# The 48-row chunk of the inner units in two products, and fp32 indices for GpSimd's table lookup

**Profiler page.** The page is one execution under the profiler, slowest core; times in us unless marked ns, Lnnn a source line. Parts: engine busy times, 40 slices in busy tenths (PEclk is TensorE's granted clock), DMA queues, the critical chain, the costliest instruction groups (busy, mean ns, idle before and its releaser), DMA issues.

```text
span 808.2 us, 16393 instructions
## 1 busy us (share of the span) xinstructions
PE 730.2 (90%) x6240; PEld 481.2 (60%) x6240; DVE 528.1 (65%) x646; ACT 431.4 (53%) x790; POOL 484.1 (60%) x180
## 2 busy tenths in 40 slices
PE   3999868988988988998998898898999999999998
PEld 3877735444444444444444444444469988998897
DVE  5666497777777777787787777787125554555353
ACT  2544403676676666677667677667942332224312
POOL 3431999999999999999999992000005320333030
PEclk9999955999999999999999999999999999999999
DMA  8999996146156256247336426610144255324500
GB/s 255 328 393 399 329 310 173 34 112 87 49 105 102 52 87 119 41 82 119 60 62 119 78 54 109 91 33 27 36 131 143 73 159 159 105 73 140 156 26 26
DMA packets 72014, 101.79 MB, mean 126 GB/s; under 512 B 24544, under 2 KB 47376, under 8 KB 71952
## 3 DMA queue, kind: packets, MB, share of 16 engines
q1 hardware_dynamic: 68784, 97.80, 47.3%
q10 hardware_dynamic: 3168, 3.15, 1.2%
HBM read 58.09 MB, written 42.21 MB: 124 GB/s over the span
## 4 chain that ended last, share of the span: by engine, by line
PE 71%; ACT 8%; DMA 7%; DVE 7%; SPq 3%; issue 2%; POOL 1%; DVEq 0%; ACTq 0%; POOLq 0%
PE ps L507 28%; PE ps L662 17%; PE ps L569 15%; ACT ering L805 7%; PE ps L555 5%; PE ps L580 5%; DVE mx L929 4%; DMA context<-ctx_sb 2%; DMA xin<-in_L_attn_x 2%; SPq L395 1%; DMA per_sum<-one_over_sums 1%; DMA kst<-qk_parts 1%; SPq L380 1%; DMA w_raw<-in_L_attn_Wo 1%; PE ps L516 1%
## 5 line engine op out<-in xcount | busy, mean ns | idle before, releaser
L929 DVE TENSOR_REDUCE mx<-ps 128x2 f32<-128x1024 f32 (+2 forms) x320 | 349.6, 1115 | 106.8 <-PE ps L555 61.8
L805 ACT ACTIVATE ering<-ps 128x512 f32<-128x512 f32 x576 | 307.0, 612 | 170.8 <-PE ps L555 136.5
L569 PE MATMUL ps<-kst,qst 48*128 48x512 f32 (+3 forms) x768 | 240.7, 424 | 55.0 <-ACT ering L805 30.7
L1043 POOL TENSOR_SCALAR lut_tmp<-idx,lut_b 128x1408 f32<-128x1408 int32 (+1 forms) x45 | 232.7, 5171 | 4.6
L569 PEld LDWEIGHTS ps<-kst,qst 48*128 48x128 f32 x768 | 115.9, 196 | 195.9 <-DVE mx L929 76.0
L580 PE MATMUL ps<-qst,kst 50*128 50x512 f32 (+3 forms) x768 | 222.8, 394 | 0.9 <-ACT ering L805 0.9
L662 PE MATMUL ps<-ering,vg 128*32 128x512 f32 (+3 forms) x1536 | 164.2, 515 | 1.0 <-ACT ctx_sb L811 0.5
L1045 POOL TENSOR_TENSOR wf<-wf,lut_tmp 128x1408 f32<-128x1408 f32 (+1 forms) x45 | 147.7, 3282 | 3.8
L580 PEld LDWEIGHTS ps<-qst,kst 50*128 50x128 f32 x768 | 113.1, 189 | 9.5 <-ACT ering L805 7.4
L1061 POOL TENSOR_TENSOR cx<-cx,per_sum 128x1024 f32<-128x1024 f32 x8 | 19.9, 2481 | 125.1 <-DMA per_sum<-one_over_sums 125.1
L823 ACT ACTIVATE gated<-ps 128x512 f32<-128x512 f32 (+1 forms) x48 | 28.7, 597 | 110.7 <-PE ps L507 110.7
(11 more groups left out here) (80 smaller groups left out, 927.7 us busy)
## 6 DMA issues: line engine op xcount, KB each, us to landing
qk_parts<-parts SPq DMA_DIRECT2D x32, 512.0 KB, 8.5
qst<-qk_parts SPq DMA_DIRECT2D x96, 128.0 KB, 4.6
kst<-qk_parts SPq DMA_DIRECT2D x96, 128.0 KB, 6.6
context<-ctx_sb SPq DMA_DIRECT2D x16, 512.0 KB, 5.9
xn_turned<-xth SPq DMA_DIRECT2D x8, 512.0 KB, 8.1
xn_turned<-xtl SPq DMA_DIRECT2D x8, 512.0 KB, 8.8
v_rows<-v_sb SPq DMA_DIRECT2D x8, 512.0 KB, 9.7
vg<-v_rows SPq DMA_DIRECT2D x32, 128.0 KB, 6.1
```

Of the source, the lines that this page charges most:

```text
L569: return nc.tensor.matmul(ps_m[i % MBANKS][:, p, o * w:(o + 1) * w], qst[r][rows, heads[o] // PAIR, qb * P:(qb + 1) * P], kst[r][rows, hea ...
L805: nc.scalar.activation(ering[:, u % ERING], unit_bank(r, g, u), ACT.Exp, scale=SCALE).then_inc(exp_done, 1)
L929: nc.vector.tensor_reduce(dst, ps_m[i % MBANKS][:, :, 0:n * w].rearrange("p e (h k) -> p e h k", k=w), AX.X, ALU.max).then_inc(reduced, 1)
L1043: then(nc.gpsimd.tensor_scalar(dst, idx[:, c0:c1], float(v), lut_b[:, v:v + 1], ALU.is_equal, ALU.mult))
```

**Old kernel.**

| | us |
|---|---|
| profiled execution, own time | 809.97 |
| its span | 808.2 |
| TensorE matmuls busy | 730.2 (90%) |
| TensorE weight loads busy | 481.2 (60%) |
| VectorE busy | 528.1 (65%) |
| ScalarE busy | 431.4 (53%) |
| GpSimd busy | 484.1 (60%) |
| GpSimd compare-and-multiply L1043, int32 in, 128x1408, x45 | 232.7, 5171 ns each |
| GpSimd add L1045, 128x1408, x45 | 147.7, 3282 ns each |
| PE's share of the chain that ended last | 71% |

**Computes.**

```python
x = L0_attn_x                                   # (4, 1024, 256) float32
xn = layernorm(x)
# attention: 16 heads of 16, causal softmax
q, k, v = (xn @ W for W in (Wq, Wk, Wv))
ctx = softmax(mask(q @ k.T) / sqrt(16)) @ v
# feed-forward: the weights are picked from a table of 16 values
w = lut[idx]                                    # gate, up: 688 x 256, down: 256 x 688
h = silu(xn @ w_gate.T) * (xn @ w_up.T)
out = x + (ctx @ Wo + bo) + h @ w_down.T
```

**Modification.** The low part of the 48-row chunk is now written into partitions 64 to 127 of the high tile, beside the high part in 0 to 63, and the down weights of this chunk stand in both halves, so that one product over 128 rows gives high by high plus low by high, and a second one over 64 rows gives high by low. The memsets that zeroed the padding go, with their semaphore. GpSimd first copies the indices in place from int32 to fp32 and compares those.

```diff
-        hid_lo = over_ring("hid_lo", [P, HT, TOK], F32R)
+        hid_lo = over_ring("hid_lo", [P, MT, TOK], F32R)
...
-            sp.dma_start(dn_idx[0:MR, MT], down_idx_t[MT * P:]).then_inc(idx_landed, 16)
+            for at in (0, HALF):
+                sp.dma_start(dn_idx[at:at + MR, MT], down_idx_t[MT * P:]).then_inc(idx_landed, 16)
...
+                        if kind == "hidden" and k == MT:
+                            nc.tensor.matmul(ps_y[b], hid_hi[:, MT, toks], dn_hi[:, MT], start=False, stop=False)
+                            mm = nc.tensor.matmul(ps_y[b], hid_hi[0:HALF, MT, toks], dn_lo[0:HALF, MT], start=False, stop=True)
+                            mm.then_inc(y_done, 1)
+                            continue
...
-                        mm = products(ps_y[b], [pair], start=(i == 0), stop=(i == len(terms) - 1))
-                        if i == len(terms) - 1:
-                            mm.then_inc(y_done, 1)
+                        products(ps_y[b], [pair], start=(i == 0), stop=False)
...
-            act.wait_ge(pad_done, 1)
+            act.wait_ge(pv_done, after(pv_done, NV * NG))
...
-                rows = P if m < MT else 64
-                nc.vector.tensor_tensor(hid_lo[0:rows, m], hid[m % 2][0:rows], hid_hi[0:rows, m], ALU.subtract).then_inc(hid_lo_done, 1)
+                if m < MT:
+                    nc.vector.tensor_tensor(hid_lo[:, m], hid[m % 2][:], hid_hi[:, m], ALU.subtract).then_inc(hid_lo_done, 1)
+                else:
+                    nc.vector.tensor_tensor(hid_hi[HALF:P, m], hid[m % 2][0:HALF], hid_hi[0:HALF, m], ALU.subtract).then_inc(hid_lo_done, 1)
...
-            pool.wait_ge(idx_landed, (4 * KC + 2) * 16)
+            pool.wait_ge(idx_landed, (4 * KC + 3) * 16)
+            idx_f = idx[:].bitcast(F32)
+            then(nc.gpsimd.tensor_copy(idx_f, idx[:]))
...
-                    then(nc.gpsimd.tensor_scalar(dst, idx[:, c0:c1], float(v), lut_b[:, v:v + 1], ALU.is_equal, ALU.mult))
+                    then(nc.gpsimd.tensor_scalar(dst, idx_f[:, c0:c1], float(v), lut_b[:, v:v + 1], ALU.is_equal, ALU.mult))
...
-            then(nc.gpsimd.memset(hid_hi[64:P, MT].bitcast(F32), 0.0))
-            nc.gpsimd.memset(hid_lo[64:P, MT].bitcast(F32), 0.0).then_inc(pad_done, 1)
-            pool.wait_ge(pad_done, 1)
```

More of the change, by code:

```diff
@@ L316, in build @@
         hid_done = sem("hid_done", 2)
-        hid_hi_done, pad_done = sem("hid_hi_done"), sem("pad_done")
+        hid_hi_done = sem("hid_hi_done")
         hid_lo_done = sem("hid_lo_done", 2)
```

**Effect.** New time over old: 1.0108, so slower.

With the change the kernel took 815.42 us (median of 4 runs, 813.36 to 817.67) against 805.93 us before (4 runs, 804.87 to 810.2). The ratio is 1.0108, with a 95% interval of 1.0062 to 1.0154: slower by about 1.1%, where 801.7 us was forecast, with a range of 798.0 to 804.8 us. The profiled execution of the changed kernel took 815.46 us, its span is 813.7 us.

What follows compares the result with a forecast made beforehand. The prediction took stage three to be bound by TensorE. Removed products save 28 x 0.117 = 3.3 us in seven tiles and 0.1 us in the last, so 805.1 - 3.4 = 801.7 us, range 798.0 to 804.8 us.

Steps and rivals of the forecast that it cites:

- Stage three is bound by TensorE, and time there counts in full: In stage three, from 615.93 us the chain of waits is 187.41 us of TensorE products without a break.
- A removed product of 256 columns is worth 0.117 us, 3.4 us in all: In stage three, 32 products go: 28 in seven tiles give 3.3 us, the last tile 0.1 us.
- the last tile's four products: In stage three's last tile, VectorE's additions follow without gaps, so only the first block's product counts, 0.1 us.
- The products that stay keep their pace: In stage three, products of 256 columns cost the distance between starts, 0.117 us each; the sum holds no cost for changing shape.
- The rival, that the weight load may no longer be hidden at a change of shape: In stage three, 0.28 us exposed at each of 64 changes, 18 us less 3.4 us, giving 820 us; slower chance 0.04.
- GpSimd is off the path: GpSimd's compare and added conversion end before 500 us, needed past 560 us; earlier gains nothing, later costs nothing below some 60 us.
- The low part's new place and the memsets give nothing: In stage three, the same-size write's wait hides behind context terms, and memsets lie beside TensorE's first products: no gain.

**Why the prediction was wrong.**

The main cause: in the chunk of 48 inner units TensorE's product over 64 rows alternates with products over 128 rows, and each change of shape costs 0.20 us, because the weight load is no longer hidden behind the product ahead. Eight changes a tile are 1.58 us, and 12.6 us in eight tiles; the 32 products saved, 0.117 us each, give back 3.7 us. That leaves 8.9 us of loss, and stage three, from its first product to the issue of the last store, went from 213.0 to 222.0 us (the kernel from 805.93 to 815.42 us, ratio 1.0108 with an interval of 1.0062 to 1.0154). With the same product taken over all 128 rows (it then adds low by low as well), and nothing else altered, the loss is gone: 803.48 us against 808.37 us before, ratio 0.9923. With the same products in another order, so that the shape changes twice a tile, it takes 807.26 us, ratio 1.0003. The kernel before with nothing but its middle product cut to 64 rows takes 822.97 us, ratio 1.0177.

That each change costs 0.20 us is shown by these runs. That it is the load that costs it is read from two things: with one shape a load of 0.19 us starts a product ahead of its product, and in the mixed sequence it starts with it; and 0.20 us is about the load's length. No run varied the length of the load.

Point by point:

- **Stage three is bound by TensorE, and time there counts in full.** Right. Eight times what a tile's period gained or lost is what stage three gained or lost, within 0.7 us, in each of the five other kernels that were run: 8.9 and 9.0 us for the changed kernel, 12.6 and 12.6 us for the one before with its middle product over 64 rows.
- **A removed product of 256 columns is worth 0.117 us, 3.4 us in all.** Right as a size. With no change of shape left, a tile is 0.46 us shorter than before, and stage three 3.2 us shorter. The forecast took the last tile's four products for hidden behind VectorE's additions except for one block, and the 3.2 us agree with that.
- **The products that stay keep their pace.** This is the step that failed: the sum put the change of shape at nothing. It took 0.117 us for all eight products of the chunk; within the chunk their starts came 0.31 us apart, those of the 128-row products as well as those of the 64-row ones, and the first product of the next tile paid too. The price of 0.117 us was read where every product has the same shape, and was carried over to a sequence of mixed shapes.
- **The rival, that the weight load may no longer be hidden at a change of shape.** It named the right mechanism with a chance of only 0.04, and gave it a poor size: 0.28 us at each of 64 changes, the whole duration of a product. The load's own duration was to be had from the trace, 0.19 us for 128 rows, and the load is what gets exposed. Sixty-four times 0.19 us less 3.4 us is 8.8 us, and the loss was 9.5 us. The 0.048 us a load that stood beside it is the busy time of overlapping loads divided by their number, and says nothing about one exposed load. The kernel before even had the sign of it in attention, where eight products over 128 rows are followed by one over 48 rows (other columns too): the load waited 0.81 us for nothing that the profile shows, and then started together with its product:

```profile
541.28 1.09 PE L662 MATMUL ps<-ering,vg 128*32 128x512 f32 x8
...
542.31 0.18 PEld L569 LDWEIGHTS ps<-kst,qst 48*128 48x128 f32 x1 [0.81 <-issue]
542.31 0.50 PE L569 MATMUL ps<-kst,qst 48*128 48x512 f32 x1
```

- **GpSimd is off the path.** Right. With fp32 indices alone the ratio was 0.9998 (0.997 to 1.0027); the compare took 5028 ns over 1408 columns either way, and the copy 3.8 us.
- **The low part's new place and the memsets give nothing.** In agreement: the kernel with the 128-row second product keeps both (the low part in the high tile, no memsets), and its stage three is shorter by what its products say. VectorE's write of the low part took 1029 ns before and 1019 ns in the changed kernel.

The Trainium skill's page "TensorEngine Tiling (Array Packing)", section Key Properties, says that changing the tiling mode drains TensorE; its section Available Configurations lists 128 rows and 64 rows as different modes. The runs agree as far as a product over 64 rows, which the profile shows as 64*128 against 128*128, is in the other mode, and they give the change a size here: 0.20 us, about one load. The Trainium skill's page "TensorE: Matmul & The Clock Gate", section The mechanism, says that a load is pulled ahead of products in flight when it goes to rows that do not conflict or to the background weight buffer. With one shape throughout, the trace agrees: loads start 0.12 us ahead of their product on the same 128 rows.

What stays open: with the 128-row second product the kernel gained 4.9 us by the medians, or 3.7 us at the near end of the ratio's interval, and stage three accounts for 3.2 us of it. The rest was not tracked down; ahead of stage three, kernels that do the same work there differ by more than that, as the last section shows.

**What to carry to other kernels.**

Where TensorE is the bound and its products follow one another without gaps, give a short contraction the same row count as its neighbours, padded with zeros or with rows whose products may be added anyway: 64 rows in place of 128 saved nothing in a product's 0.117 us (four 64-row products in a row took 0.67 us with one change of 0.20 us in it, four 128-row ones 0.47 us), and each change cost 0.20 us. If two shapes are needed, put those of one shape together; eight changes a tile cost 1.57 us, two cost 0.38 us. When a change mixes shapes, price it with the load's own duration from the trace, not with the pace of a stretch of one shape, and look in the trace that you have for a place where such shapes already meet: a load that starts together with its product is not hidden there.

**What was not expected of the hardware.**

The 128-row product next to a 64-row one is as slow as its neighbour (0.31 us between starts, both ways), so a look at the 64-row group alone would have found only half of the loss.

GpSimd's compare-and-multiply over 128x1408 takes 5028 ns on int32 input and 5028 ns on fp32 input (3.6 ns a column in both), so the choice between these two makes no difference to it.

Stage three begins anywhere from 586.19 us (fp32 indices alone) to 593.99 us (middle product over 64 rows) in the six profiles, though these kernels do the same work on TensorE ahead of it. Part of that spread arises between 100 and 150 us, where from 100 to 140 us the granted clock is 0.50, the lower level of 1.2 GHz, in all six: the kernel that reaches stage three first starts 285 products in that stretch, the one that reaches it last 243. The order of the others does not follow this count throughout, and why the kernels differ there was not tested. The busy times of that stretch (columns: busy us and starts of PE, PEld, DVE, ACT, POOL, then granted clock, DMA share, GB/s), first of the changed kernel:

```profile
100.00:150.00 50.00, 40.84 (x281) 21.31 (x279) 40.38 (x40) 14.38 (x28) 48.89 (x13) 0.60 0.74 200
```

and of the kernel before:

```profile
100.00:150.00 50.00, 40.08 (x261) 20.81 (x259) 39.59 (x40) 12.93 (x25) 48.89 (x13) 0.57 0.76 214
```

The changed kernel starts 20 products more here, and its stage three begins 3.5 us earlier (588.39 against 591.90 us). This is why the spans of two single profiles differ by only 5.5 us where stage three differs by 9.0 us: a small change is read within its stage, not from two spans.
